# Later sends of routed rows, and one VectorE product per group of records, in a graph, attention and expert layer

**Profiler page.** The page is one execution under the profiler, slowest core; times in us unless marked ns, Lnnn a source line. Parts: engine busy times, 40 slices in busy tenths (PEclk is TensorE's granted clock), DMA queues, the critical chain, the costliest instruction groups (busy, mean ns, idle before and its releaser), DMA issues.

```text
span 1228.5 us, 14893 instructions
## 1 busy us (share of the span) xinstructions
PE 873.4 (71%) x4316; PEld 672.3 (55%) x4316; DVE 665.4 (54%) x1845; ACT 235.8 (19%) x550; POOL 617.9 (50%) x571
## 2 busy tenths in 40 slices
PE   2237756299993467787778686878788695867995
PEld 1125545289972345565556464655656473645774
DVE  5699999747673754544535254443536263543221
ACT  1113300035531100021212021111112020211442
POOL 0000000277774353757576775767676767741333
PEclk9559976599997665689879778787879698986998
DMA  5101120285566231425344443434353544433332
GB/s 153 62 13 31 36 107 1 57 240 142 137 173 215 63 94 55 137 68 117 90 125 103 120 120 88 117 78 125 101 126 96 123 108 111 110 71 74 50 55 35
DMA packets 81314, 120.56 MB, mean 98 GB/s; under 512 B 16594, under 2 KB 62273, under 8 KB 81237
## 3 DMA queue, kind: packets, MB, share of 16 engines
q0 software_dynamic: 36064, 72.86, 25.0%
q1 hardware_dynamic: 42340, 44.72, 12.0%
q10 hardware_dynamic: 2832, 2.03, 0.7%
HBM read 90.96 MB, written 28.55 MB: 97 GB/s over the span
## 4 chain that ended last, share of the span: by engine, by line
PE 36%; issue 20%; DVE 15%; DMA 14%; POOL 12%; ACT 1%; SPq 1%; POOLq 0%; DVEq 0%; ACTq 0%
DMA rows<-table,slot_col 10%; PE bank L899 10%; POOL rows L696 7%; DVE fields L1135 4%; PE bank L912 4%; DMA x_in<-in_x 3%; POOL out L715 2%; PE bank L1000 2%; DVE hot_lane L1126 2%; POOL routed L705 2%; PE bank L909 2%; DVE seen L1084 2%; PE bank L1021 2%; PE bank L1002 2%; PE bank L1001 2%
## 5 line engine op out<-in xcount | busy, mean ns | idle before, releaser
L696 POOL DMA_INDIRECT rows<-table,slot_col x450 | 463.0, 1029 | 380.5 <-DVEq L1173 234.7
L899 PE MATMUL bank<-rows,onehot 128*125 128x256 f32 x900 | 316.0, 463 | 156.4 <-DMA rows<-table,slot_col 155.7
L899 PEld LDWEIGHTS bank<-rows,onehot 128*125 128x125 f32 x900 | 180.0, 227 | 214.8 <-DMA rows<-table,slot_col 144.8
L715 POOL DMA_INDIRECT out<-y,x_blk x56 | 90.2, 1611 | 92.6 <-DMA out<-y,x_blk 52.1
L705 POOL DMA_INDIRECT routed<-z,to_row x50 | 62.2, 1243 | 131.6 <-issue 121.9
L1188 DVE TENSOR_TENSOR onehot<-lane_row,slot_row 128x750 f32<-128x750 f32 x75 | 70.0, 933 | 51.3 <-PE bank L899 50.1
L1380 DVE TENSOR_TENSOR x_l<-bank,x_h 128x256 fp32r<-128x256 f32 x56 | 23.5, 420 | 119.1 <-ACT x_h L806 119.1
L1021 PE MATMUL bank<-w2h,h_h 128*128 x224 | 73.6, 329 | 0.0
L1190 DVE TENSOR_TENSOR onehot<-onehot,slot_w 128x750 f32<-128x750 f32 x75 | 70.6, 941 | 2.6
L1135 DVE TENSOR_TENSOR fields<-mask,vals 128x600 bf16<-128x600 bf16 x102 | 70.7, 764 | 0.0
L1383 DVE TENSOR_TENSOR h_l<-bank,h_h 128x512 fp32r<-128x512 f32 x56 | 38.6, 689 | 57.8 <-ACT h_h L816 57.4
(11 more groups left out here) (243 smaller groups left out, 1520.6 us busy)
## 6 DMA issues: line engine op xcount, KB each, us to landing
x_blk<-routed SPq DMA_DIRECT2D x56, 129.0 KB, 3.1
rows<-table,slot_col POOLq DMA_INDIRECT x450, 3.3
w2l<-in_L_ffn_W SPq DMA_DIRECT2D x8, 512.0 KB, 11.3
w1l<-in_L_ffn_W SPq DMA_DIRECT2D x8, 512.0 KB, 10.2
table<-g_out SPq DMA_DIRECT2D x25, 125.0 KB
extra<-zeros SPq DMA_DIRECT2D x8, 390.6 KB
x_keep<-in_x SPq DMA_DIRECT2D x25, 125.0 KB
extra_in<-extra SPq DMA_DIRECT2D x25, 125.0 KB
```

The costliest lines, as they stand in the source:

```text
L696: pool.indirect_dma_start(rows[:, x_ % RING, :], None, table, bass.IndirectOffsetOnAxis(ap=slot_col[:, x_ // C, x_ % C:x_ % C + 1], axis=0))\
L715: pool.indirect_dma_start(out, bass.IndirectOffsetOnAxis(ap=x_blk[:, k % XBUF, D + 1:ROW].bitcast(I32), axis=0), y[:, k % YBUF, :], None, ...
L899: pe.matmul(agg[t % 2][0:T, :], onehot[:, (i * parts_of(0) + part) % 2, x_ % PER_PAIR % PART, :], rows[:, x_ % RING, :], start=c == 0, sto ...
```

**Timings so far.**

| what | us |
|---|---|
| median of 3 runs (1232.36 to 1237.15) | 1235.57 |
| the profiled execution, its own time | 1230.4 |
| its span in the profile | 1228.5 |
| busy in the span: PE (TensorE) | 873.4 (71%) |
| busy: DVE (VectorE) | 665.4 (54%) |
| busy: POOL (GpSimd) | 617.9 (50%) |
| busy: ACT (ScalarE) | 235.8 (19%) |

**Reference program.**

```python
def reference(...):
    xn = _layernorm(x)
    # graph: gather rows by dst, weigh, sum by src
    gathered = edge_weight[:, None] * xn[dst]
    gnn = relu(segment_sum(gathered, src, 3125) @ gnn_weight)
    # linear attention, 8 heads of 32
    q, k = elu(xn @ wq + bq) + 1, elu(xn @ wk + bk) + 1
    v = xn @ wv + bv
    kv, k_sum = einsum('blhd,blhe->bhde', k, v), sum(k, axis=1)
    mix = (einsum('blhd,bhde->blhe', q, kv) / (q . k_sum + 1e-6)) @ wo + bo
    x = x + gnn + mix
    # experts, the two best of eight
    z = _layernorm(_layernorm(x)) * gamma + beta
    w, idx = softmax_top_2(z @ Wr + br)
    y = sum over e of w_e * (gelu(z @ W1[e] + b1[e]) @ W2[e] + b2[e])
    return x + y
```

**Patch.** The position of the sends goes from `end` + 13.5 to `end` + 22, that of "table" from 14.5 to 13.5, "landed" from 20 to 29; the first slot of a pair goes from `end` + 28 to `end` + 36 and the earliest fetch from `end` + 20.5 to `end` + 29.5. The tile `fields` is laid by number, tile and column, and not by number, pair of columns, tile and column of the pair; one VectorE product of 6 x 25 x 23 numbers takes the place of six of 12 x 25 x 2 numbers.

```diff
-ROUTE = (("x2", 0), ("norm", 1), ("turn", 5), ("logits", 7), ("rank", 10.5), ("start", 12.5), ("send", 13.5), ("table", 14.5), ("landed", 20))
+ROUTE = (("x2", 0), ("norm", 1), ("turn", 5), ("logits", 7), ("rank", 10.5), ("start", 12.5), ("table", 13.5), ("send", 22), ("landed", 29))
...
-        pos = max(end + 28, pos)
+        pos = max(end + 36, pos)
...
-                at.append((max(pos - 12, end + 20.5), 8, "fetch", k, 0))
+                at.append((max(pos - 12, end + 29.5), 8, "fetch", k, 0))
...
-            fields = sb("fields", [P, 2, FIELDS, (COLS + 1) // 2, NT, 2], BF16, placing)
+            fields = sb("fields", [P, 2, FIELDS, NT, COLS], BF16, placing)
...
-                        pe.matmul(place_p[w % 2].rearrange("p (f t) -> p f t", f=FIELDS), hot_lane[:, w % 2, :, j], fields[:, w % 2, :, j // 2, :, j % 2],
+                        pe.matmul(place_p[w % 2].rearrange("p (f t) -> p f t", f=FIELDS), hot_lane[:, w % 2, :, j], fields[:, w % 2, :, :, j],
                                   start=j == 0, stop=j == n - 1)
                     for j in range(SPILL):
                         m = pe.matmul(spill_p.rearrange("p (f t) -> p f t", f=FIELDS), hot_lane[:, w % 2, :, n + j],
-                                      fields[:, w % 2, :, (n - SPILL + j) // 2, :, (n - SPILL + j) % 2], start=w == 0 and j == 0,
+                                      fields[:, w % 2, :, :, n - SPILL + j], start=w == 0 and j == 0,
                                       stop=w == NW - 1 and j == SPILL - 1, skip_group_check=True)
...
-                    n = COLS + 1
-                    for f in range(FIELDS):
-                        m = dve.tensor_tensor(fields[:, w % 2, f, :, :, :], mask[:, :, lo:lo + n].rearrange("p t (a u) -> p a t u", u=2),
-                                              vals[:, f, lo:lo + n].rearrange("p (a u) -> p a u", u=2).unsqueeze(2).to_broadcast([P, n // 2, NT, 2]),
-                                              ALU.mult)
-                    m.then_inc(field_set, 1)
+                    dve.tensor_tensor(fields[:, w % 2, :, :, :],
+                                      mask[:, :, lo:lo + n].unsqueeze(1).to_broadcast([P, FIELDS, NT, n]),
+                                      vals[:, :, lo:lo + n].unsqueeze(2).to_broadcast([P, FIELDS, NT, n]),
+                                      ALU.mult).then_inc(field_set, 1)
```

**Effect.** The kernel now needs 0.67% more time.

The changed kernel took 1235.81 us (median, 1231.85 to 1241.61), the kernel before 1228.49 us (1219.53 to 1237.15, over 20 runs of each; the three runs of the table ahead had given 1235.57): 1.0067 of the time before, 95% interval 1.0045 to 1.009. It is 0.7% slower, where 6% less was forecast. This small difference hides two large ones.

The account below looks back on a forecast made before the run. The prediction took VectorE to bound the placing of records and GpSimd's order the summing of rows: 1235.6 - 30 (placing) - 50 (sends) + 7 (one more slot) = 1163 us, range 1125 to 1195.

Parts of the forecast that it names:

- VectorE's product: Placing of records: one product of 3450 numbers takes 2.0 us, saving 2.2 us a group, 37 us over seventeen groups.
- the price of TensorE's wider stride: Placing of records: TensorE, already 56.81 us busy there, reads columns with a wider stride, so 30 us counted, not 37.
- its outcome on the slow side: Whole kernel: old product rate, TensorE bounds placing at about a microsecond more per group, sends' wait moves; about 1260 us, 0.03.
- The sends: Summing of rows: GpSimd's waits ahead of sends, 6.4 us a pair, vanish nine sums later; eleven pairs would give 70 us.
- the next bound: Summing of rows: TensorE, 160.77 of 210 us busy, becomes the bound, so 50 us counted of 70.
- The end: After the last sum: fetch and expert slots set eight places later leave about one more slot, 7 us.
- the first term: Placing of records: 30 us less from the one product, after TensorE's wider stride.
- the second: Summing of rows: 50 us less from later sends, with TensorE as next bound.
- the third: After the last sum: 7 us more for one more slot.

**Why the prediction was wrong.**

**The main cause of the outcome: in the new record layout TensorE reads the records with a step of 46 bytes and not 4, the placing of the records becomes slower, the first sum starts 72 us later, and this eats the 66 us that the later sends bring.** The two parts of the change are separate and of opposite sign. With the new order of the steps alone (sends, slots and fetches later, records laid as before) the kernel took 1163.1 us, 0.9466 of the time before; with the record layout as well, 1235.8 us.

**VectorE's product: right.** The prediction put the one product of 3450 numbers that VectorE makes for a group of 23 columns at 2.0 us, in place of 4.2 us for the six. It took 2.03 us. The Trainium skill, on the page "VectorE: DVE Perf Modes", section "Mode 2×_1P — pack two bf16 into one 32-bit read", has two results per cycle for 16-bit operands of step 1 that are aligned to 4 bytes. The size of the gain agrees with such a doubling: 3450 numbers in 2028 ns are 1.70 per ns, and 3600 in 4.2 us were 0.86 per ns. The condition on the step does not tell the two apart, as the runs of two neighbours had a step of 1 as well. With runs of 4 and of 8 neighbours six products took 3.0 and 2.6 us, so the length of the run counts; why is not shown.

**The step that failed: the price of TensorE's wider stride.** The prediction saw that the columns would be read with a wider stride, and took 7 us off a gain of 37 us for it; even its outcome on the slow side had only a microsecond more per group. Measured, the 23 matmuls that place a group went from 2.0 us (at 2.4 GHz; 3.0 at 1.2) to 6.13 us, and with the 8 for the spilled records to 8.27 us. The bound of the placing passed from VectorE, 8.45 us a group, to TensorE, 9.57 us a group at its barest, and 16.6 us while TensorE also had the table to make. VectorE's busy time fell from 88.62 to 36.18 of the same 93 us, in part because only six or seven groups were done there and not eleven, and what it saved was worth nothing. In place of 30 us gained, the first sum started 72 us later. The row that could have warned was there: TensorE's 56.81 busy us of 93, of which 42.1 (31.4 and 10.7) went to the very matmuls whose reads the diff changed. A change that makes an operand of the second-busiest engine costlier has to be priced as a factor on that engine's time, and not as a deduction from the first engine's gain.

**That it is the step.** Padding the rows of the changed kernel, so that the step is 48 bytes and not 46, changed nothing (6.13 us, 1234.3 us in all): it is not odd alignment. With the records stored so that TensorE reads neighbours, the matmuls were back at 3.07 us at 1.2 GHz. The clock is not it: 23 matmuls filled 6.00 us at a granted clock of 0.98 as at 0.50. It has a smaller part beside it. Over the whole placing the granted clock fell from 0.82 to 0.56, and the other matmuls there do follow it: four of the table took 0.9 to 1.1 us before at 2.4 GHz, and 1.7 to 2.1 us at 1.2 GHz. TensorE was busy some 26 us longer with these others (ranks, transposes, table), against 87 us longer with the matmuls of the records. How much of the 72 us the clock alone would have cost was not taken apart. Nor is the single product the cause: six products of 600 numbers, stored with a step of 16 bytes, gave 6.2 us and a time of 1234.7 us. With 8 bytes the 23 matmuls took 3.4 to 3.6 us, and the kernel 1168.5 us.

A pattern fits these numbers: 150 numbers in 6.13 / 23 = 267 ns are 1.78 ns a number, nearly the same at every step from 16 bytes on (1.80 at 16), and 0.98 ns at 8 bytes, a little over half. It looks as if TensorE fetched pieces of 16 bytes at a fixed rate, and shared a piece among the numbers in it. That is worked out from five steps, and no run shows the pieces themselves. The Trainium skill, on the page "Advanced Engine Details and Errata", section "SBUF Cachelines", states cachelines of 16 bytes, and that two hits on one are needed to absorb the access latency. The flat cost from 16 bytes on agrees with the first; at 8 bytes, with two numbers in 16 bytes, the matmuls were still 1.7 times as long as at 4 bytes and 2.4 GHz (3.4 against 2.0 us), so the second holds here only in part. On the page "SBUF — State Buffer", section "Door 1: The DMA port swizzle (why `[64,N]` ≈ `[32,N]`)", a note lets bf16 stride by 8 numbers for free; 8 numbers are the 16 bytes that cost the full 6.2 us here, and the measurement decides.

**The sends: the mechanism was right, the size too small.** The prediction read that GpSimd, whose order paces the sums, stood still ahead of each pair's sends (the transfers of routed rows to their experts) for rank and row numbers that were not ready, 6.4 us a pair, and that nine sums later they would be. With the new order alone this wait fell from 121.9 to 22.9 us over the whole span. The prediction took 70 us as all that there was, from a stretch late in the sums; earlier pairs wait longer, up to 19.5 us at once. Of these it counted 50 us, in the belief that TensorE would become the next bound, and the sums became 73.8 us shorter. TensorE did take back a part: the gathers' waits for it rose from 30.3 to 54.2 us, 42.0 of them in the first 352 us of the sums. In 413 us behind that no gather waited for it longer than 0.3 us at a time, and GpSimd was busy for 323.6 us, where it had been 287.9: there its order, and not TensorE, fits as the bound. The rival, that the later slots (the blocks of routed rows that the experts take) rather than the later sends brought this, fell: slots moved by themselves left the wait ahead of the sends at 130.2 us, and the one run was some 18 us slower (1247.1 against 1228.7 us).

**The end: right.** One more slot after the last sum was put at 7 us. After the start of the last sum 23 of GpSimd's transfers to the output follow, where it was 22. The stretch from the last sum to the end grew by 3.6 us with the new order alone and by 7.8 us with the whole change.

So of the sum 1235.6 - 30 - 50 + 7, the first term had the wrong sign and was off by 102 us, the second was 24 us too small, and the third was about right.

**What to carry to other kernels.**

A layout has two sides: before an operand is laid out anew so that its writer runs faster, look at the step with which its reader will walk it, and at how busy the reader is. Here, against a step of 4 bytes at 2.4 GHz, 8 bytes cost 1.7 times and 16 or more three times; transposing to please the reader cost the writer 7.7 times. And an engine that issues transfers in a fixed order should come to a step only when its input is surely there: moving the four sends of each pair, and the slots that need them, eight to nine places back was worth 5% by itself.

**What the runs showed of the hardware.**

- TensorE's moving operand, bf16, in the matmuls that place the records: 0.58 ns a number at a step of 4 bytes and 2.4 GHz (2.0 us / 23 / 150), 0.98 ns at 8 bytes, 1.78 to 1.80 ns at 16, 46 and 48 bytes, at 46 bytes the same at both clock levels. At 4 bytes the weight loads beside the matmuls took as long (1.97 us for 23), so 0.58 ns need not be the price of that step.
- The stationary operand of the same matmuls (`hot_lane`) has a step of 62 bytes all along, and its 23 loads of 128 columns took 1.97 us before at 2.4 GHz, 0.67 ns a number, far from the 1.78 ns of the moving operand. That a wide step is free there is not shown: from 92 to 150 us, at 2.4 GHz, one such load lasted 144 ns by its record, and one of the neighbouring tiles of constants, with a step of 2 bytes, 97 to 99 ns.
- VectorE writing 2-byte numbers with a step of 300 bytes took 15.66 us for 3450, 4.5 ns a number, where rows of 23 neighbours took 0.59 ns a number (2.03 us). Which part of the 15.66 us the step of the output alone explains was not taken apart further.
- The loss and the gain did not touch each other: with the whole change the sums took 775.7 us after a start at 317.2 us, and with the new order alone 777.9 us after one at 248.3 us.
